# Tap tables laid out ahead of a depthwise 7x7 convolution, and its matmuls and splits reordered

## What was changed

- The attention's SyncE program issues two more transfers in each of its 256 steps: they write, for one of the 256 pairs of channel and kernel, the inner taps and the side taps into two new DRAM tensors, in the order in which the convolution's tables hold them.
- The convolution fills `cv_tk` from the first of these with 8 transfers per group of 8 channels, as before, but in runs of 608 instead of 266 f16 elements; `cv_tk` has its rows outermost for that. It fills `cv_ts` with one transfer instead of 14.
- TensorE does the inner matmuls of the first 16 channels of a strip, then waits for the sides, then does the side matmuls of these 16; the other 16 channels go one by one as before. The wait for the sides stands behind the inner matmuls.
- All five splits of the next strip stand before the first gate of a strip.
- Counters that count how often a queue passed a wait are merged into one semaphore in four stages (left out below).

```diff
@@ -575,7 +575,8 @@
         rec_ready, rb_ready, r_done, og_ready = sem("at_rec"), sem("at_rb"), sem("at_r_done"), sem("at_og")
         g1_ready = sem("at_g1_ready")
         w_done, x1_ready, acc_done, pool_own = sem("at_w_done"), sem("at_x1_ready"), sem("at_acc"), sem("at_pool")
-        sp_passed, dve_passed = sem("at_spp"), sem("at_dvep")
+        sp_passed = dve_passed = sem("at_passed")
+        tables_out = sem("at_tables")
         STORES = 4
 
         block = ctx.enter_context(nc.Block())
...
@@ -615,6 +616,15 @@
                     sp.dma_start(row_of(halo[t], r + BH), x1[s][:, t, :].rearrange("p (q c) -> p q c", c=CCH))\
                         .then_inc(stored[s], 16)
 
+            def tables(i):
+
+                line, part = 2 * PITCH, SIDE * SPAN * SROW
+                sp.dma_start(d["tapx"][:, :, ds(i, 1), :].rearrange("m t o k -> m t (o k)"),
+                             bass.AP(d["flat"].tensor, i * FLAT, [[1, BW], [line, TAPS], [1, line]])).then_inc(tables_out, 16)
+                sp.dma_start(d["sidex"][:, ds(i, 1), :].rearrange("(a j) o k -> a j (o k)", j=SIDE),
+                             bass.AP(d["side"].tensor, i * part, [[SROW, BH + 2 * R], [SPAN * SROW, SIDE], [1, BH * SROW]]))\
+                    .then_inc(tables_out, 16)
+
             for r in range(RING):
                 load(r, r)
             for r in range(2):
...
@@ -631,8 +641,11 @@
                     store(i - 3, u - 3)
                     if before(i, N + 1):
                         load_x(i - 1, u - 1)
+                if before(i, N):
+                    tables(i)
 
             rows(sp, step)
+            sp.wait_ge(tables_out, N * 2 * 16)
             for s in range(2):
                 sp.wait_ge(stored[s], N // 2 * STORES * 16)
 
...
@@ -1132,7 +1145,7 @@
 
         xl = [sb(f"cv_xl{s}", [SIDES_P, 2, XR, WB, CCH], F16) for s in range(2)]
         ts = [sb(f"cv_ts{g}", [SIDES_P, TG, 2, BH * 2, 2, R], F16) for g in range(TGS)]
-        tk = [sb(f"cv_tk{g}", [P, TG, 2, WROWS, 2, PITCH], F16) for g in range(TGS)]
+        tk = [sb(f"cv_tk{g}", [P, WROWS, TG, 2, 2, PITCH], F16) for g in range(TGS)]
         h = [sb(f"cv_h{s}", [P, SUB, P]) for s in range(2)]
         soft = sb("cv_soft", [P, SUB, P])
         cp = [ctx.enter_context(nc.psum_tensor(f"cv_cp{s}", [P, EG, BH, 2, BW], F32)) for s in range(EGS)]
...
@@ -1150,12 +1163,13 @@
         GPS = CCH // EG
         gate_done, mag_ready, soft_own, soft_ready, h_ready = (sem(f"cv_{x}") for x in
                                                                ("gate", "mag", "softo", "softr", "hr"))
-        sp_passed, pool_passed, act_passed = sem("cv_spp"), sem("cv_poolp"), sem("cv_actp")
+        sp_passed = pool_passed = act_passed = sem("cv_passed")
         OWN_DMAS = 4 * R
         CORNERS = 2
-        TAP_DMAS = BH + ROWS_IN
-
-        SPLIT_BEFORE = {0: (0, 1), 1: (2,), 2: (3,), 3: (4,)}
+        TAP_DMAS = BH + 1
+        FIRST = EGS * EG
+
+        SPLIT_BEFORE = {0: tuple(range(PIECES))}
         block = ctx.enter_context(nc.Block())
 
         @block.sync
...
@@ -1210,17 +1224,16 @@
 
                 sp.wait_ge(zeroed, g + 1)
                 hold(sp, group_done, q * (STRIPS * GPS) + (g + 1) * (TG // EG), sp_passed)
+                block = TG * 2 * 2 * PITCH
                 for hm in range(BH):
-                    taps = bass.AP(d["flat"].tensor, q * (CCH * 2 * FLAT) + g * TG * 2 * FLAT,
-                                   [[1, BW], [FLAT, TG * 2], [1, TAPROWS]])
-                    sp.dma_start(tk[g][hm * BW:(hm + 1) * BW, :, :, BH - 1 - hm:BH - 1 - hm + TAPS]
-                                 .rearrange("p c h r k u -> p (c h) (r k u)"), taps).then_inc(tk_in[g], 16)
-                part = SIDE * SPAN * SROW
-                for a in range(ROWS_IN):
-                    taps = bass.AP(d["side"].tensor, q * (CCH * 2 * part) + g * TG * 2 * part + a * SROW,
-                                   [[SPAN * SROW, SIDE], [part, TG * 2], [1, BH * SROW]])
-                    sp.dma_start(ts[g][a * SIDE:(a + 1) * SIDE].rearrange("p c h x i r -> p (c h) (x i r)"), taps)\
-                        .then_inc(tk_in[g], 16)
+                    taps = bass.AP(d["tapx"].tensor, q * (TGS * block) + g * block,
+                                   [[TAPS * 2 * C * 2 * PITCH, BW], [2 * C * 2 * PITCH, TAPS], [1, block]])
+                    sp.dma_start(tk[g][hm * BW:(hm + 1) * BW, BH - 1 - hm:BH - 1 - hm + TAPS]
+                                 .rearrange("p r c h k u -> p r (c h k u)"), taps).then_inc(tk_in[g], 16)
+                edge = TG * 2 * BH * SROW
+                sp.dma_start(ts[g][:, :, :, :, :, :].rearrange("p c h x i r -> p (c h x i r)"),
+                             bass.AP(d["sidex"].tensor, q * (TGS * edge) + g * edge, [[2 * C * BH * SROW, SIDES_P], [1, edge]]))\
+                    .then_inc(tk_in[g], 16)
 
             sp.sem_inc(group_done, GPS)
 
...
@@ -1277,41 +1290,53 @@
 
         @block.tensor
         def _(pe):
-            def products(k, cl, out):
-
-                t, edge = tk[cl // TG][:, cl % TG], ts[cl // TG][:, cl % TG]
+            def inside(k, cl, out):
+
                 last = None
                 for high, parts in ((0, (0, 1)), (1, (0,))):
                     for mr, nr, orow, arow in rows3:
                         blocks = xc[k][:, high, arow:arow + SROWS, :, cl].rearrange("p a b -> p (a b)")
                         for part in parts:
-                            taps = t[:, part, mr:mr + nr].rearrange("p r k u -> p (r k) u")[:, :, 0:BW]
-                            to = out[:, orow:orow + nr].rearrange("p r k u -> p (r k) u")
-                            last = nc.tensor.matmul(to, blocks, taps, start=last is None, stop=False)
+                            last = nc.tensor.matmul(out[:, orow:orow + nr], blocks,
+                                                    tk[cl // TG][:, mr:mr + nr, cl % TG, part, :, 0:BW],
+                                                    start=last is None and cl % 2 == 0, stop=False)
+
+            def edges(k, cl, out):
+
+                to = out[:, :].rearrange("p r k u -> p (r k) u")
+                for high, parts in ((0, (0, 1)), (1, (0,))):
                     for part in parts:
-
-
-                        to = out[:, :].rearrange("p r k u -> p (r k) u")
-                        last = nc.tensor.matmul(pair(to[:, :, BW - R:BW], R - BW), xl[k][:, high, 1:1 + SROWS, :, cl].rearrange("p a b -> p (a b)"),
-                                                edge[:, part], start=False, stop=high == 1)
+                        last = nc.tensor.matmul(pair(to[:, :, BW - R:BW], R - BW),
+                                                xl[k][:, high, 1:1 + SROWS, :, cl].rearrange("p a b -> p (a b)"),
+                                                ts[cl // TG][:, cl % TG, part], start=False, stop=high == 1 and cl % 2 == 1)
                 return last
 
             pe.sem_inc(group_used, EGS)
             with pe.Fori(0, NCC) as q:
                 with pe.Fori(0, STRIPS // 2) as m:
                     for k in range(2):
-
-                        pe.wait_ge(low_ready, q * (STRIPS * PIECES) + (m * (2 * PIECES) + (k + 2) * PIECES))
-                        pe.wait_ge(xl_in[k], q * (STRIPS // 2 * CORNERS * 16) + (m * (CORNERS * 16) + CORNERS * 16))
-                        for cl in range(CCH):
-                            g = cl // EG
+                        def taps_and_bank(cl):
                             if cl % TG == 0:
                                 pe.wait_ge(tk_in[cl // TG], q * (TAP_DMAS * 16) + TAP_DMAS * 16)
                             if cl % EG == 0:
-                                pe.wait_ge(group_used, q * (STRIPS * GPS) + (m * (2 * GPS) + (k * GPS + g + 1)))
-                            last = products(k, cl, cp[g % EGS][:, cl % EG])
+                                pe.wait_ge(group_used, q * (STRIPS * GPS) + (m * (2 * GPS) + (k * GPS + cl // EG + 1)))
+
+                        def finish(cl):
+                            last = edges(k, cl, cp[cl // EG % EGS][:, cl % EG])
                             if cl % EG == EG - 1:
                                 last.then_inc(group_done, 1)
+
+                        pe.wait_ge(low_ready, q * (STRIPS * PIECES) + (m * (2 * PIECES) + (k + 2) * PIECES))
+                        for cl in range(FIRST):
+                            taps_and_bank(cl)
+                            inside(k, cl, cp[cl // EG % EGS][:, cl % EG])
+                        pe.wait_ge(xl_in[k], q * (STRIPS // 2 * CORNERS * 16) + (m * (CORNERS * 16) + CORNERS * 16))
+                        for cl in range(FIRST):
+                            finish(cl)
+                        for cl in range(FIRST, CCH):
+                            taps_and_bank(cl)
+                            inside(k, cl, cp[cl // EG % EGS][:, cl % EG])
+                            finish(cl)
 
         def split(eng, m, k, j, n):
 
...
@@ -1593,6 +1618,8 @@
```

(6 more changed lines are left out.)

## The program it belongs to

```python
x = x + _L0_conv_ref(_gn(x), ...)          # row attention, 4 heads of 32
# layer 1, on _gn(x), per channel c (C = 128), H = W = 256, 7x7 kernels:
gate_A = sigmoid(circular_conv(x, gate_A_kernel))
gate_B = sigmoid(circular_conv(x, gate_B_kernel))
a_t = circular_conv(ones_like_broadcast, A_kernel) * gate_A
b_t = circular_conv(x, B_kernel) * gate_B
log_coeffs = -softplus(a_t); log_values = -softplus(-a_t) + log(softplus(b_t) + EPS)
log_h = associative_scan over T = 8 equal steps
x = x + exp(log_h[-1]) @ W_out + b_out
```

## Baseline

| what | value |
|---|---|
| median of 3 runs | 3637.21 us |
| profiled execution, its own time | 3634.86 us |
| its span in the trace | 3633.1 us |
| TensorE busy over the span | 2743.4 us (76%) |
| VectorE busy | 2327.3 us (64%) |
| ScalarE busy | 2219.5 us (61%) |
| GpSimd busy | 1696.7 us (47%) |
| attention, 2000 to 2050 us: TensorE busy, DMA share | 47.74 of 50 us, 0.33 |
| convolution, 2371 to 3185 us: TensorE, VectorE, ScalarE, GpSimd busy | 500.35, 434.31, 357.79, 421.08 of 814 us |
| same, DMA share by chunk | 0.62, 0.60, 0.62, 0.45 |

### Profiler output for the unedited kernel

How to read it: one execution, slowest core, us unless ns; L and a number is a source line. 1 busy time by engine, 2 the same in 40 slices (tenths; PEclk the granted TensorE clock), 3 DMA queues, 4 the chain that set the end, 5 groups by cost and what they waited for, 6 DMA issues and landing times. The chain is left out here.

```text
span 3633.1 us, 91795 instructions
## 1 busy us (share of the span) xinstructions
PE 2743.4 (76%) x25364; PEld 2186.2 (60%) x25364; DVE 2327.3 (64%) x6899; ACT 2219.5 (61%) x6015; POOL 1696.7 (47%) x1718
## 2 busy tenths in 40 slices
PE   0799969999999999999999997067365556725465
PEld 0344457777777777777777775067365555725464
DVE  8655558888888888888888886746464564411222
ACT  0577758888888888888888886135343443511122
POOL 0355624444444444444444444465473664113344
PEclk9999989999999999999999999578687787867899
DMA  9455423333333333333333333565647466276654
GB/s 399 152 195 206 174 69 76 76 76 77 77 76 75 77 77 77 76 75 77 76 76 76 76 77 66 122 148 140 146 147 138 146 152 152 85 263 248 247 190 183
DMA packets 617494, 467.01 MB, mean 129 GB/s; under 512 B 334001, under 2 KB 533150, under 8 KB 603422
## 3 DMA queue, kind: packets, MB, share of 16 engines
q1 hardware_dynamic: 609054, 363.23, 38.4%
q10 hardware_dynamic: 8352, 102.76, 7.2%
HBM read 268.86 MB, written 171.86 MB: 121 GB/s over the span
## 5 line engine op out<-in xcount | busy, mean ns | idle before, releaser
L863 ACT ACTIVATE at_p<-at_p,at_top 128x256 f32<-128x256 f32 x2048 | 1018.5, 499 | 263.5 <-DVE at_top L776 240.2
L776 DVE CUSTOM_DVE_ANT_0 at_p<-at_s,nbias 128x256 f32<-128x256 f32 x2048 | 754.3, 415 | 276.7 <-issue 147.8
L1290 PE MATMUL cv_cp<-cv_tk,cv_xc 128*128 128x96 f16 (+1 forms) x4608 | 498.9, 254 | 385.4 <-DMA cv_xl<-cv_xl 235.7
L1290 PEld LDWEIGHTS cv_cp<-cv_tk,cv_xc 128*128 128x128 f16 x4608 | 471.5, 156 | 397.7 <-issue 388.5
L906 POOL TENSOR_TENSOR at_rb<-at_rec,half 128x256 f32<-128x256 f32 x256 | 157.6, 616 | 902.6 <-DVE at_rec L791 902.6
L696 PE MATMUL at_ptp<-ident,at_p 128*128 128x128 f32 x4096 | 532.5, 273 | 1.9 <-ACT at_pt L871 1.3
L696 PEld LDWEIGHTS at_ptp<-ident,at_p 128*128 128x128 f32 x4096 | 469.8, 141 | 31.4 <-ACT at_p L863 2.2
L1262 POOL TENSOR_TENSOR cv_raw<-cv_raw,mean 128x1024 f32<-128x1024 f32 x78 | 232.8, 2985 | 356.8 <-DMA cv_raw<-x_halo 355.0
L863 ACT ACTIVATION_READ_ACCUMULATOR at_p<-at_p,at_top 128x1 f32 x2048 | 385.2, 188 | 0.0
L681 PE MATMUL at_s<-at_qk 32*128 32x256 f32 x4096 | 293.3, 398 | 85.5 <-ACT at_gate L855 84.4
L785 DVE COPY at_pt<-at_ptp 128x512 f32<-128x512 f32 x512 | 349.3, 682 | 0.8 <-PE at_ptp L696 0.8
(11 more groups left out here) (164 smaller groups left out, 5649.4 us busy)
## 6 DMA issues: line engine op xcount, KB each, us to landing
cv_raw<-x_halo SPq DMA_DIRECT2D x80, 512.0 KB, 4.8
st_x<-in_x_dram ACTq DMA_DIRECT2D x8, 4096.0 KB, 18.4
zn_transposed<-no_z SPq DMA_DIRECT2D x128, 256.0 KB, 2.1
at_znt<-zn_transposed SPq DMA_DIRECT2D x256, 128.0 KB, 2.2
at_x<-in_x_dram SPq DMA_DIRECT2D x512, 64.0 KB
x_rows<-at_x SPq DMA_DIRECT2D x512, 64.0 KB
x_halo<-at_x SPq DMA_DIRECT2D x512, 64.0 KB
hidden<-cv_h ACTq DMA_DIRECT2D x32, 1024.0 KB, 4.9
```

Of the source, the lines that this page charges most:

```text
L776: last = dve.tensor_tensor_reduce(out=probs[u % 2][:, h, j, :], in0=s_ps[h][:, j, :], in1=b["nbias"][:, j, h, :], scale=1.0, scalar=3.0e38 ...
L863: last = act.activation(row, row, ACT.Exp, scale=-1.0, bias=top[u % 2][:, j, h:h + 1], accum_out=tot[u % 2][:, j, h:h + 1])
L1290: last = nc.tensor.matmul(to, blocks, taps, start=last is None, stop=False)
```

## Measured

Change in run time: +1.9%.

The changed kernel takes 3706.85 us (median of 4 runs, 3695.9 to 3709.06) against 3636.11 us before: the ratio is 1.019, with a 95% interval of 1.0168 to 1.0212. It is slower by 71 us, where 3542 us had been forecast.

The account below looks back on a forecast made before the run. The prediction took VectorE to set the convolution's pace and SyncE's 1.34 us wait per step as the attention's slack. 3637 less 125 (convolution) plus 30 (attention) gave 3542 us, range 3475 to 3625.

Parts of the forecast that it names:

- the price of two transfers: Attention, SyncE's queue: two more transfers at 0.9 us each and less use all 1.34 us of slack; 30 us added.
- less on a quieter queue: Attention: the two added transfers cost less than the side tables' 0.9 us each, leaving about 0.12 us overrun per step.
- The way to the other side: Attention: small-run DRAM copies take 1.0 us and more, overrun 0.6 us per step, 155 us, about 3667 us; slower 0.13.
- shorter strips: Convolution, VectorE: splits and first gates fall from 16.7 to 13 us, 3.5 us less on some 12 strips: 40 us.
- three chunk ends: Convolution: most of the 30 us excess of a chunk's first strip goes, some 25 us at each end: 75 us.
- the start: Start of the convolution stage: 10 us saved.

## Looking back

### Why the prediction was wrong

**The main cause.** The kernel is 71 us slower because SyncE's queue ran out of time in the attention. Before, the queue issued seven transfers in each of the 256 steps, one per image row, and then waited 1.34 us for TensorE; that wait was its whole slack. The two table transfers, copies of the inner and the side taps from DRAM to DRAM, take about 2.15 us of queue time, the 1.34 us and the 0.80 us by which a step grew on average over the whole attention. The queue never waited again, the step grew from 6.88 to 7.73 us in the loop's steady part, and the attention ended 204.8 us later. The convolution gave back 141.5 us. Two runs show the cause: with the inner-tap transfer alone the queue's wait fell by 0.95 us per step and the kernel stayed at 3634.41 us (ratio 0.9994); with both transfers issued by GpSimd instead, the changed kernel took 3509.98 us, 197 us less, and the attention was as fast as before.

**The step that failed: the price of two transfers.** The prediction saw the 1.34 us of slack and that two transfers would use all of it, and then put the overrun at 0.12 us per step, 30 us in all. The attention grew by 204.8 us over 256 steps, 0.80 us each. Two things were wrong. The price was "0.9 us each and less", taken from the side-table loads of the convolution, which are another kind of transfer; the side-tap transfer from DRAM to DRAM is issued in 0.91 us and then has a gap behind it, so that it costs some 1.2 us (2.15 less 0.95; in the trace the next issue mostly follows 1.2 to 1.3 us after its start), while the inner-tap transfer costs 0.95 us, about that price. And the number did not follow from its own terms: twice 0.9 less 1.34 is 0.46 us per step, 118 us, which would have taken nearly all of the forecast gain. The "less on a quieter queue" carried the forecast: 0.12 us needs 0.73 us each. The same 14 side-table loads do take 9.9 to 10.0 us, 0.71 us each, elsewhere in the trace before, but nothing showed that this would hold for copies from DRAM to DRAM, and it did not.

**The way to the other side was the right one.** An overrun of 0.6 us per step and 3667 us were named as the strongest way in which the time could end above that of before, with transfers of 1.0 us and more as its condition. That is what happened; only the overrun was 0.80 us, so that the attention grew by 205 us and not by 155.

**The convolution's gain came out, in part by luck.** The prediction gave it 125 us: 40 from shorter strips, 75 at three chunk ends, 10 at the start. It gained 141.5 us, but in other shares. The convolution goes through four chunks of channels, each in four strips of the image; VectorE splits a strip's input into f16 parts, and a strip is measured here from its first split to the next strip's. By these starts in the two traces, the chunk ends gave 60 us, the strips between them 54, the stretch behind the last split 16 and the start 12. The strips were put too low and the ends too high. Strips inside a chunk went from about 44 to about 39 us between their first splits, and the strip at a chunk's end from 74.8 to 52.3 us. The parts of the change do not add up one by one: the splits alone gave 31 us (3605.87 us), the splits with the new matmul order 49 us (3588.28 us), and the tables, by difference, the rest. Without the tables the new order mostly moved a wait: TensorE's wait for the sides fell from 235.7 to 63.4 us, and the wait for side tables rose from 13.6 to 131.6 us.

**Not traffic.** The rival was that many small runs between DRAM tensors slow the attention's own loads. VectorE did wait for input rows in the changed kernel (71.1 us from 600 to 2100 us), but behind a queue that had no time left: the attention's row loads that the profile times landed 2.2 us after their issue, as before; the inner-tap copies alone, more than half of the small runs, cost nothing; and with the copies issued by GpSimd the DMA share was higher than in the changed kernel, 0.36 against 0.32, and the step was back at 6.88 us. The Trainium skill, page "DMA: Bandwidth & Descriptors", section "Issuing engines are not separate DMA queues", says that transfers from different engines end on the same 16 DMA engines, and that issuing from several of them only saves time on the issuing sequencer, "which is usually small relative to the DMA itself". The runs agree with the first part: with GpSimd as issuer the row loads landed no sooner (2.5 us), and what came back was the queue's time. They differ from the last part here: the two transfers cost the queue about 2.15 us per step, and they land 2.5 and 2.3 us after their issue where GpSimd issues them.

### What to carry to other kernels

A queue that only issues transfers has a budget per step too: its waits are its slack, and each added transfer takes its issue time and the gap behind it out of that slack. Up to the slack it was free here, beyond it every step of the loop grew by the whole excess. So work moved "behind" a long loop has to be summed against the wait of the queue that issues it, at the price of the same kind of transfer. An engine that idles in that loop can issue it instead: GpSimd, idle half of the time here, did so without lengthening a step, at 10 us once behind the loop. When two estimates meet at such an edge, carry the difference out in full: it decides the sign.

### What the runs showed of the hardware

- The issue time of a transfer on SyncE's queue does not follow its size. A load of 128 KB was issued in 0.37 us, a store of 64 KB in 512 runs of 128 bytes in 0.40 us, the copy of 112 runs of 76 bytes between DRAM tensors in 0.68 us, and that of 84 runs of 192 bytes in 0.91 us (medians).
- GpSimd issued the same two copies in 0.56 and 0.58 us by the profile, less than SyncE, and did so beside its own work without a cost to the attention. The inner-tap copy landed 2.5 us after its issue from either engine. From GpSimd the two copies travelled as 64 packets per step, from SyncE as about 220.
